# Product-key attention: the candidates and the index row of the row pick move from SBUF into a PSUM bank

**Profiler page.** How to read it: one execution, slowest core, us unless ns; L and a number is a source line. 1 busy time by engine, 2 the same in 40 slices (tenths; PEclk the granted TensorE clock), 3 DMA queues, 4 the chain that set the end, 5 groups by cost and what they waited for, 6 DMA issues and landing times.

```text
span 10704.9 us, 113170 instructions
## 1 busy us (share of the span) xinstructions
PE 7510.4 (70%) x29040; PEld 5732.6 (54%) x29040; DVE 5506.8 (51%) x23698; ACT 4098.3 (38%) x12195; POOL 8057.5 (75%) x8202
## 2 busy tenths in 40 slices
PE   6776767677676776767767677676766767667666
PEld 4555555555555555555555455455555555555444
DVE  5555554555545555455554555545554555555543
ACT  3433433344343433433334334333433334334322
POOL 3777777777777777777777777777777777777777
PEclk7888888888888888888888888888888888888878
DMA  2333333333333333333333333333333333333333
GB/s 76 102 103 109 103 108 103 103 107 103 108 103 108 101 102 109 103 109 103 102 109 103 109 103 102 108 103 108 103 102 108 103 107 102 103 108 104 103 103 98
DMA packets 421129, 1111.26 MB, mean 104 GB/s; under 512 B 132627, under 2 KB 149523, under 8 KB 420116
## 3 DMA queue, kind: packets, MB, share of 16 engines
q0 software_dynamic: 393216, 1074.27, 35.2%
q1 hardware_dynamic: 27284, 29.64, 0.9%
HBM read 1099.19 MB, written 4.19 MB: 103 GB/s over the span
## 4 chain that ended last, share of the span: by engine, by line
POOL 67%; issue 22%; PE 6%; DVE 2%; ACT 1%; DMA 1%; POOLq 1%; SPq 0%; DVEq 0%; ACTq 0%
POOL rows L289 67%; PE bank L422 3%; DMA rows<-table,row_i 1%; PE bank L435 1%; PE bank L400 0%; ACT diag L619 0%; POOLq L286 0%; PE bank L368 0%; ACT L610 0%; PE bank L339 0%; ACT prob L632 0%; DVE yb L965 0%; PE bank L358 0%; PE bank L438 0%; DVE nrow L949 0%
## 5 line engine op out<-in xcount | busy, mean ns | idle before, releaser
L289 POOL DMA_INDIRECT rows<-table,row_i x8192 | 8056.2, 983 | 2629.3 <-issue 2613.2
L422 PE MATMUL bank<-rows,diag 128*128 128x256 f32 x16384 | 4647.1, 450 | 2067.9 <-DMA rows<-table,row_i 1965.3
L422 PEld LDWEIGHTS bank<-rows,diag 128*128 128x128 f32 x16384 | 3750.4, 232 | 2937.2 <-issue 2079.6
L619 ACT ACTIVATE diag<-ident,wgt 128x128 f32<-128x128 f32 x8192 | 2441.5, 389 | 3.4 <-DVE wgt L943 3.4
L625 ACT ACTIVATE kv<-bank 128x256 f32<-128x256 f32 x512 | 196.1, 383 | 4995.2 <-PE bank L422 4995.2
L883 DVE MAX8 half<-bank 128x8 f32<-128x128 f32 x1024 | 254.0, 289 | 2518.2 <-PE bank L410 2506.7
L435 PE MATMUL bank<-kT,qT 128*128 128x128 f32 (+3 forms) x1024 | 443.2, 520 | 170.7 <-DVE kT L961 170.7
L929 DVE TENSOR_TENSOR pick<-iota,pos 128x864 f32<-128x864 f32 x512 | 542.5, 1060 | 17.6
L932 DVE TENSOR_TENSOR pick<-pick,cand 128x864 f32<-128x864 f32 x512 | 542.2, 1059 | 17.8
L935 DVE TENSOR_REDUCE row_f<-pick 128x16 f32<-128x864 f32 x512 | 539.1, 1053 | 17.8
L632 ACT ACTIVATE prob<-bank,nrow 128x128 f32<-128x128 f32 (+3 forms) x512 | 270.1, 527 | 665.1 <-DVE nrow L949 665.1
(11 more groups left out here) (130 smaller groups left out, 7880.6 us busy)
## 6 DMA issues: line engine op xcount, KB each, us to landing
rows<-table,row_i POOLq DMA_INDIRECT x8192, 2.8
adj_sb<-adjT SPq DMA_DIRECT2D x16, 1024.0 KB
xb<-x_in SPq DMA_DIRECT2D x16, 256.0 KB, 2.9
out<-yb SPq DMA_DIRECT2D x15, 256.0 KB, 3.0
w_sb<-w SPq DMA_DIRECT2D x2, 1024.0 KB
rows<-wpkT SPq DMA_DIRECT2D x1, 512.0 KB
rows<-keysT SPq DMA_DIRECT2D x1, 512.0 KB
wq_sb<-wq SPq DMA_DIRECT2D x1, 512.0 KB
```

Source lines behind the costliest of these rows:

```text
L289: pool.indirect_dma_start(rows[:, GROUP * ring + k, :], None, table, bass.IndirectOffsetOnAxis(ap=row_i[:, par, t, GROUP * g + k:GROUP * g ...
L422: last = mm(kv_ps[:, 0:2 * D], diag[:, t % 2, k, :], rows[:, slot, :], start=(k == 0), stop=(k == TOPK - 1))
L619: last = A(diag[:, t % 2, k, :], ident[:, :], ACT.Copy, scale=wgt[:, par, t, k:k + 1])
```

**Old kernel.**

| | us |
|---|---|
| median of 3 timed runs | 10707.14 |
| lowest and highest of them | 10703.01 and 10715.32 |
| profiled execution, from its first to its last instruction | 10704.9 |
| GpSimd's first fetch of the run starts | 136.2 |
| GpSimd's last fetch of the run starts | 10686.7 |

**Reference program.**

```python
x = x + graph_attention_0(layernorm(x), adj)
x = x + experts(layernorm(x))
x = x + graph_attention_1(layernorm(x), adj)

h = layernorm(x)
q = (h @ Wq) * 128 ** -0.5                          # 8 heads of 128
qk = (h @ Wq_pk)                                    # 2 halves, 8 heads of 64
sim = einsum('pbnhd,pkhd->pbnhk', qk, pk_keys)      # 128 scores per half
scores, idx = top_k(sim, 16)
index = idx[0][:, None] + 128 * idx[1][None, :]     # 16 x 16 pairs
score = scores[0][:, None] + scores[1][None, :]
final_scores, pk_idx = top_k(score, 16)
rows = take_along_axis(index, pk_idx) + 16384 * head
w = softmax(final_scores)
k = einsum('k,kd->d', w, keys_table[rows])          # per token and head
v = einsum('k,kd->d', w, values_table[rows])
out = causal_softmax(q @ k.T) @ v
x = x + concat_heads(out) @ Wo
```

**Change tried.**

`cand` and a copy of `iota` (`iota_ps`) now lie in bank 0, behind the 256 columns of the scores: 108 columns of candidates and 54 of indices. The copy is made once, in `query_keys`, after the bank's other use in the prologue, and TensorE waits for it (`setup_cp` 3 in place of 2). The pair tables are written into the bank (L909), the searches in plane 0 read the bank (L915 to L918), L929 reads `iota_ps` and L932 reads `cand` plane 1 from the bank. Since TensorE may not write bank 0 while VectorE uses it, `sim_used` is no longer set by the second search in the scores but by the multiplication L932. The SBUF copy of `iota` stays for the gates (L836, L839).

```diff
-        cand = sb("cand", [P, 2, NC])
...
         sim_ps = bank[0]
+        cand = bank[0][:, 2 * NKEY:2 * NKEY + 2 * NC].rearrange("p (k c) -> p k c", c=NC)
+        iota_ps = bank[0][:, 2 * NKEY + 2 * NC:2 * NKEY + 3 * NC]
...
                 if step == GATE:
-                    pe.wait_ge(setup_cp, 2)
+                    pe.wait_ge(setup_cp, 3)
...
                 last.then_inc(setup_cp, 1)
+                dve.wait_ge(setup_cp, 2)
+                V.tensor_copy(iota_ps, iota_i[:, :]).then_inc(setup_cp, 1)
...
                 for p in range(2):
-                    ins = V.max_index(half_i[:, p, 0:8], half[:, 0, p, 0:8], sim[p])
-                    if p == 1:
-                        ins.then_inc(sim_used, 1)
-                    else:
-                        mark(ins)
+                    mark(V.max_index(half_i[:, p, 0:8], half[:, 0, p, 0:8], sim[p]))
...
-                c = mark(V.tensor_tensor(pick[:, :, :], iota[:, :].unsqueeze(1).to_broadcast(shape),
+                c = mark(V.tensor_tensor(pick[:, :, :], iota_ps.unsqueeze(1).to_broadcast(shape),
                                          pos[:, :].unsqueeze(2).to_broadcast(shape), ALU.is_equal))
                 after(c)
-                c = mark(V.tensor_tensor(pick[:, :, :], pick[:, :, :],
-                                         cand[:, 1, :].unsqueeze(1).to_broadcast(shape), ALU.mult))
-                after(c)
+                V.tensor_tensor(pick[:, :, :], pick[:, :, :],
+                                cand[:, 1, :].unsqueeze(1).to_broadcast(shape), ALU.mult).then_inc(sim_used, 1)
+                dve.wait_ge(sim_used, n + 1)
                 c = mark(V.tensor_reduce(row_f[:, :], pick[:, :, :], AX.X, ALU.add))
```

**Estimate beforehand.** GpSimd's unbroken fetches were taken as the bound. From 10704.9 us, -259 for the picks, -24 for other stretch and +0.5 for the prologue gave 10422.4; with 2.2 for the timed median, 10425 us, range 10400 to 10466.

**After the run.** The edit saved 2.6% of the run time.

The changed kernel takes 10428.57 us (median of 4 runs, 10425.76 to 10429.71), the kernel before 10710.65 (10703.01 to 10715.32, with one run more than above): a ratio of 0.9737, with a 95% interval of 0.9723 to 0.9751. The forecast was 10425 us, within 10400 to 10466.

What follows compares the result with a forecast made beforehand.

Steps and rivals of the forecast that it cites:

- GpSimd is the bound and waits for nothing to speak of: GpSimd's 8192 fetches run without a break, 0.946 us each plus 0.305 us pause; only fetch duration or waits move the end.
- -259 us from the picks: Fetches beside the picks' L929 and L932 lose their stretch, 0.507 us a pick over 511 picks: -259 us, other end 0.
- -24 us from the rest: Stretch from other operations, above all the mask L755: half of 48 us goes, -24 us, ends 0 and -48.
- 0 us for the later `sim_used`: TensorE's scores wait for L932, 52 us in all, replacing waits for rows; GpSimd has over 40 us of cover: cost 0.
- +0.5 us for PSUM and the prologue: VectorE using the bank, plus a small copy, shows only in the prologue's first pick: +0.5 us, ends 0 and 2.4.
- TensorE's wait for rows, 1630 to 1700 us: Expected sign in the changed profile: TensorE's wait for fetched rows falls from 1965.3 us to some 1630 to 1700 us.
- no hold is lifted: Rival: pick's size or write holds the fetches, or the stretch has another source; 10707 us, chance 0.04.
- TensorE becomes the bound: Rival: held scores put the pick on TensorE's path, up to 5.3 us a pick; 11430 us, chance 0.03.
- One of the two still holds: Rival: L932, reading SBUF first and bank second, still holds fetches, costing 158 us; 10606 us, up to 10677, chance 0.04.

Runs made afterwards that it cites:

- two extra-operation kernels: Changed kernel plus one unused 864 wide comparison in every pick: with both inputs in SBUF 10629.86 us, with iota read from the bank 10423.11 us.
- the first two kernels: The change with only iota in the bank, 10659.33 us, and with only cand in the bank, 10687.68 us; kernel before 10725.63 us on that chip.
- second profile of the changed kernel: The changed kernel run again, nothing altered, beside later kernels on another chip: 10428.82 us, 0.9743 of the kernel before.
- the extra operation in the bank: Changed kernel plus one unused 864 wide comparison in every pick, with iota read from the bank: 10423.11 us against 10428.82.
- the first set: Three kernels on one chip: only iota in the bank 10659.33 us, only cand 10687.68, kernel before with late sim_used 10724.91; kernel before 10725.63.

**Why the prediction was right, and where a term was off.**

- *GpSimd is the bound and waits for nothing to speak of.* Right: the pauses stayed at 2628.5 us (9 of them for TensorE and VectorE), the fetches' sum fell by 277.6 and the span by 277.2.
- *-259 us from the picks.* Right in mechanism and size. The last batch's heads lost all their stretch (60.52 us for 64 fetches, where seven with picks took 438.02 / 7 = 62.57 on average). The two extra-operation kernels show that the inputs are the cause, and the first two kernels that both had to change. By the fetches that were held, the picks' share was 262 us, so 259 was 3 too small. L965, which the prediction counted as one input in SBUF, reads `prec` besides `yb`, as its row shows; the extra operation makes the point without it. The rule of the Trainium skill (SBUF — State Buffer, Who interferes with whom) on two SBUF inputs against a GpSimd instruction that reads SBUF agrees with the 203 us between the two extra operations. By its inference, marked there as one, that a two-tensor operation takes only the read side while the making of descriptors needs the write side, the picks would have left the fetches alone; the 203 us say otherwise for these indirect fetches, and the measurement decides. Which step of a held fetch waits, no run here shows.
- *-24 us from the rest.* The term was mis-sized: the rest fell from 48 to 29 us, not to 24. Followed fetch by fetch, where the picks have 262 us, it fell from 45 to 29, by 16. The error of 3 in the picks' term and that of 8 here partly cancel in the forecast. I had halved all of the rest. The halving held for the smaller operations, 16 to 8 us, but the mask's 30 places fell from 28.5 to 20.9 only. The step that failed is that a fetch, without the hold before it, may start anywhere against the mask and so loses half a microsecond on average: it lost 0.70. In 10 of the 30 places the fetch starts 0.66 to 0.68 us after the mask, as here:

```profile
2784.01 0.95 POOL L277 DMA_INDIRECT rows<-table,row_i  x1 [0.30 <-issue]
2784.59 1.42 DVE L745 TENSOR_SCALAR neg<-adj_sb 128x2048 f32<-128x2048 int32 x1
2785.26 1.56 POOL L277 DMA_INDIRECT rows<-table,row_i  x1 [0.30 <-issue]
```

  The fetch starts 0.67 us after the mask and no longer 0.08 as in the earlier trace rows, and it loses 0.61 us and no longer 1.0. The mask itself is longer there, 1.42 us. That the hold before sets the beat fits the other kernels too. With the comparison holding, a fetch starts 0.07 to 0.09 us after the mask in 23 of 30 places (kernel before) and 18 of 30 (only `cand` in the bank). With the multiplication holding (only `iota` in the bank), it starts 0.12 us ahead of the mask in 22 of 30, and loses 0.5 us:

```profile
2846.58 1.69 POOL L277 DMA_INDIRECT rows<-table,row_i  x1 [0.30 <-issue]
...
2848.57 1.45 POOL L277 DMA_INDIRECT rows<-table,row_i  x1 [0.30 <-issue]
2848.69 1.21 DVE L745 TENSOR_SCALAR neg<-adj_sb 128x2048 f32<-128x2048 int32 x1
```

  No kernel was made to set the beat and nothing else, and what sets it where no pick holds is open.
- *0 us for the later `sim_used`.* Right: 0.9998 with that part alone. Its size was larger than told: 87.2 us of waits in the changed kernel, not 52. With the late signal alone it was 62.0. The faster pace does not account for the rest: with only `iota` in the bank, a run of 10657.6 us, it was 84.9, and with only `cand`, 10669.0 us, 66.8. What makes it larger was not tried.
- *+0.5 us for PSUM and the prologue.* Too small to tell. The first fetch starts at 135.4 and not 136.2 us; and from the start of the last fetch to the end it is 19.5 us and not 18.2. In the second profile of the changed kernel these are 136.5 and 18.9, so executions differ by more than the term. The two wide operations are no slower from a bank. VectorE as a whole is busy 5537.6 us and not 5506.8: 0.06 us more a pick, where I had 0.15.
- *TensorE's wait for rows, 1630 to 1700 us.* It is 1699.8, at the edge.
- The rivals: "no hold is lifted" and "TensorE becomes the bound" are out by the time and by the extra operation in the bank. "One of the two still holds" is out by the fetches beside both operations, none of which is held. As a price it fits the multiplication alone (10659 us, in its 10606 to 10677), while the comparison alone took 10688, above it, on a chip where the kernel before took 10725.63. Its 158 us for the multiplication, from fetches that start at any moment alike, was too small: it was 215.5.

**What to carry to other kernels.**

Where GpSimd issues indirect fetches without a break, look at the difference between the median and the mean of their durations: here nearly all of it was time that VectorE took from them, and a timeline shows whose operation ends 0.82 us before a held fetch does. Moving one of two SBUF inputs of a long VectorE operation into a free corner of a PSUM bank left its duration as it was here and freed the fetches. The price is that the bank is given back to TensorE later, which cost no time here, where TensorE waits for rows anyway. Do it for all operations that follow each other closely, since the one that is left takes over the hits. An operation with one SBUF input can hold fetches as well, as the mask does, and a slower engine can then be the better place for it.

**What the runs showed that I had not expected.**

- The hold works both ways for the mask, but only for a part of a fetch's time. In the changed kernel the mask takes 1.40 to 1.42 us in the ten places where it starts 0.58 to 0.59 us after a fetch does (2784.59 in the rows above). In all others it takes 1.22, also where it starts inside a fetch, 0.17 to 0.28 us after the fetch's start or 0.83 and more.
- The ordinary fetch is not quite the same in every execution: its median is 946 ns in the profiles before and after, but 949 on the chip of the first set with `iota` alone and with the late signal, as these lines of the two show. It is not the chip alone: with `cand` alone, on the same chip, it is 946. 3 ns x 8192 are 25 us, and the kernel before ranged from 10705.45 to 10739.65 us on that chip. What sets it was not tried.

```profile
L277 POOL DMA_INDIRECT rows<-table,row_i x8192: 942/949/1873, 136.4 to 10639.3; - x200
```

```profile
L289 POOL DMA_INDIRECT rows<-table,row_i x8192: 942/949/1967, 136.7 to 10721.6; - x200
```

- 541 us more work on VectorE (with the input in the bank) made the run 5.7 us shorter: the fetches took 7773.7 us instead of 7778.6, so the other holds fell a little differently.
